# Indexed row gathers on GpSimd: empty list entries left out by a bound on the index instead of reading a row of zeros

## The chip, the cores and the metric

The kernel runs on one core of a Trainium2 chip. The metric is the device time of one execution in microseconds (us). Three runs of the kernel before gave 2388.67 to 2390.73 us, median 2390.31 us.

A core has TensorE (PE), VectorE (DVE), ScalarE (ACT, the activation engine), GpSimd (POOL) and SyncE (SP). Each has its own instruction stream and waits for the others on semaphores. Sixteen DMA engines move data for all of them. Here SP starts the plain transfers and POOL starts the indexed ones.

## The reference, cut to what matters

The input is 16 graphs of 1024 nodes with 64 features each, and one 1024 x 1024 matrix of zeros and ones for each graph. An entry is one with probability 1/256, so a node has about 4 neighbours. Four layers follow each other, each with a layer norm, a ReLU and a residual. Layers 0, 1 and 3 multiply by the (normalised) adjacency matrix. Layer 2 is the one that matters here:

```python
adj_d = _dilate_adj(adj, mask)                     # drops some neighbours of nodes with more than 10
agg = _weighted_nanquantile_agg(x, adj_d > 0)      # per node and feature, over itself and its neighbours:
#   sort their values; 0.25 * quantile(0.25) + 0.5 * quantile(0.5) + 0.25 * quantile(0.75)
out = x + agg
h = relu(out @ W1 + b1);  y = h @ W2 + b2
```

A quantile over neighbours needs their feature rows side by side, so the kernel gathers them by index and sorts them.

## The kernel before, in words

Nodes are held as 8 tiles of 128 (one node per partition). The program works in turns, one graph further in each. In a turn, up to five graphs are at different stages, named by role: **n** (adjacency loaded and cast), **b** (layers 0 and 1), **p** (end of layer 1, neighbour lists, gather), **c** (sort and quantiles of layer 2), **d** (rest of layer 2, layer 3). Graph g is b in turn g, p in turn g+1, c in turn g+2, d in turn g+3. The order of each engine's work in a turn is written out by hand.

**Lists.** DVE makes a list of 8 indices for every node of each tile (`row_list`, L1146), and 16 for up to 128 "wide" nodes, those with 8 or more neighbours (`wide_lists`). `row_numbers` (L1150, L1151) turns them into row numbers. An entry that holds no neighbour gets number N = 1024, and row 1024 of the table in DRAM is zero: the table `h2_rows` has N + P = 1152 rows, and SP writes the last 128 with zeros at the start (L329). SP also stores the layer-2 input of each graph to the table's first 1024 rows (`store_h2`, L313).

**Gather.** `gather` (L388) issues 72 indexed DMAs on POOL for each graph. Each brings one row of 64 floats (256 B) to each of 128 partitions, into the tile `slots`: for each of 8 node tiles the slots 1 to 7 (56 DMAs), then 16 for the wide nodes: columns WIDE_A (slots 0 to 7) and WIDE_B (slots 0 to 7). Slot 0 of the node tiles is the node's own row, which ACT copies in (`own_rows`, L476). The gather is paced: two semaphores alternate, and a DMA is issued only when the one two before it in the same graph has landed (`at_least` at L396, IN_FLIGHT = 2). A gather starts when the graph's numbers are listed (`rows_listed`) and its table is stored; from graph 2 on also when the slots of graph g-2 have been read (`slots_read`).

The slots of even and odd graphs are the first 8 and the last 8 of 24, and the middle 8 are shared for sorting.

**DVE in a turn.** In order: normalisations, the lists of p, `row_numbers(p)`, then the wait for the whole gather of c (L1265), `slow_v(c)`, which loads a flag into a register and branches (L859; the branch is for graphs with more than 128 wide nodes, and these inputs have none), then `sort_1` (L969) to `sort_6`, merging, weighing, `narrow_sum` (which signals `slots_read`, L1065), and the other work of b, c and n.

**ACT in a turn** ends with `feature_rows("agg", c)` and `hidden(c, 0)` (L480). The next turn begins with `deviation("norm0", b)` (L448) and `hidden(d, 1)` (L480).

Of the kernel before, what the change touches and what calls it, by code (L numbers as in the profile page):

```python
# [8 lines left out]
SLOTS = 8  # L9
# [39 lines left out]
def gnn_stack(nc, x_in, adj, nodemask, w_l0, w_l1, b_l1, w1, b1, w2, b2, w_l3, b_l3, out):  # L49
# [4 lines left out]
    B, N, C = x_in.shape  # L54
    P = 128
# [3 lines left out]
    F = T * C  # L59
# [2 lines left out]
    RING = 2  # L62
    COLS = T + 2
    WIDE_A, WIDE_B = T, T + 1
    ROWS = N + P
    GATHERS = (SLOTS - 1) * T + LIST
    IN_FLIGHT = 2

    x_v = x_in.rearrange("b (t p) c -> b p t c", p=P)
    out_v = out.rearrange("b (t p) c -> b p t c", p=P)  # L70
    adj_v = adj.rearrange("b (t p) m -> b t p m", p=P)
    table = [nc.dram_tensor(f"h2_rows{i}", (ROWS, C), f32, kind="Internal").ap() for i in range(2)]

    turns = []
    for i in range(-1, B + 3):
# [15 lines left out]
    with ctx:  # L91
# [6 lines left out]
        def sem(name):  # L98
            return ctx.enter_context(nc.semaphore(name))
# [89 lines left out]
                      for i in range(2)]  # L189
# [16 lines left out]

        const_in, const_pool, const_pe, const_act = [sem(n) for n in ("const_in", "const_pool", "const_pe",
                                                                      "const_act")]
        zero_rows = sem("zero_rows")
        x_loaded = sem("x_loaded")  # L210
        adj_loaded = [sem(f"adj_loaded{i}") for i in range(RING)]
        cast_done = sem("cast_done")
# [11 lines left out]
        flag_ready = sem("flag_ready")  # L224
        gathered = [[sem(f"gathered{i}_{k}") for k in range(IN_FLIGHT)] for i in range(2)]
        slots_read = sem("slots_read")
        wide_summed = sem("wide_summed")
        result_ready = sem("result_ready")
        out_done = sem("out_done")
# [25 lines left out]
        def settle(engine):  # L255
            engine.sem_inc(settled, 1)
# [30 lines left out]
        @block.sync  # L287
        def _(sp):
            for dst, src in [(w_l0_sb[:, :], w_l0), (w_l1_rows[:, :], w_l1), (w1_sb[:, :], w1),
                             (b1_sb[:, :], b1.unsqueeze(1)), (w2_sb[:, :], w2), (w_l3_sb[:, :], w_l3),  # L290
                             (w_l1_sb[C:C + 1, 0:C], b_l1.unsqueeze(0)),
                             (bias_in[:, 0, :], b2.partition_broadcast(3)),
                             (bias_in[:, 1, :], b_l3.partition_broadcast(3)),
                             (mask_raw[:, :], nodemask.rearrange("b (t p) -> (b t) p", p=P))]:
                sp.dma_start(dst, src).then_inc(const_in, 16)

            def load_adjacency(g, tile_range):
                for t in tile_range:
                    k = g * T + t
                    at_least(sp, cast_done, k + 1 - RING)  # L300
                    settle(sp)
                    sp.dma_start(adj_f[:, k % RING, :], adj_v[g, t]).then_inc(adj_loaded[k % RING], 16)

            def load_x(g):
                if g >= 4:
                    sp.wait_ge(out_done, (g - 3) * 16)
                    settle(sp)
                sp.dma_start(tiles(x[g % 4]), x_v[g]).then_inc(x_loaded, 16)

            def store_h2(g):  # L310
                sp.wait_ge(h2_ready, g + 1)
                settle(sp)
                sp.dma_start(table[g % 2][0:N, :].rearrange("(t p) c -> p t c", p=P),  # L313
                             tiles(h2[g % 3])).then_inc(h2_stored[g % 2], 16)

            def store_result(g):
                sp.wait_ge(result_ready, g + 1)
                settle(sp)
                sp.dma_start(out_v[g], tiles(x[g % 4])).then_inc(out_done, 16)

            for turn in turns:
                n, p, d = [turn[role] for role in "npd"]
                if n is not None:
                    load_adjacency(n, range(RING))
                if n == 0:
                    sp.wait_ge(const_pool, 1)
                    settle(sp)
                    for i in range(2):
                        sp.dma_start(table[i][N:ROWS, :], zeros[:, :]).then_inc(zero_rows, 16)  # L329
                if p is not None:  # L330
                    store_h2(p)
                if d is not None:
                    store_result(d)
                if n is not None:
                    load_x(n)
                    load_adjacency(n, range(RING, T))
            sp.wait_ge(out_done, B * 16)
            sp.wait_ge(zero_rows, 32)


        @block.gpsimd
        def _(pool):
# [45 lines left out]
            def gather(g):  # L388
                par = g % 2
                first = row_no[par]  # L390
                earlier = (g // 2) * GATHERS
                issued = [earlier]

                def row(column, s, t):
                    one = gathered[par][issued[0] % IN_FLIGHT]
                    at_least(pool, one, (issued[0] // IN_FLIGHT) * 16)  # L396
                    issued[0] += 1
                    pool.indirect_dma_start(  # L398
                        out=slots[:, slot_of(par, s), t * C:(t + 1) * C], out_offset=None, in_=table[par][:, :],
                        in_offset=bass.IndirectOffsetOnAxis(ap=first[:, column:column + 1], axis=0))\  # L400
                        .then_inc(one, 16)

                pool.wait_ge(rows_listed, g + 1)
                pool.wait_ge(h2_stored[par], (g // 2 + 1) * 16)
                if g == 0:
                    pool.wait_ge(zero_rows, 32)
                if g >= 2:
                    pool.wait_ge(slots_read, g - 1)
                settle(pool)
                for t in range(T):  # L410
                    for s in range(1, SLOTS):
                        row(t * SLOTS + s - 1, s, t)
                row(COLS * SLOTS, 0, WIDE_A)
                for s in range(1, SLOTS):
                    row(WIDE_A * SLOTS + s - 1, s, WIDE_A)
                for s in range(SLOTS):
                    row(WIDE_B * SLOTS + s - 1, s, WIDE_B)
# [7 lines left out]
        def _(act):  # L425
# [36 lines left out]
            def layer1_parts(g, i):  # L462
# [6 lines left out]
                                          ACT.Copy, scale=d1[g % 2][:, 2 * i + t:2 * i + t + 1])  # L469
                last.then_inc(misc_free, 1)  # L470

            def own_rows(g):
                act.wait_ge(h2_ready, g + 1)
                if g >= 2:
                    act.wait_ge(slots_read, g - 1)
                act.activation(slots[:, slot_of(g % 2, 0), 0:F], h2[g % 3][:, :], ACT.Copy).then_inc(h2_in_slot, 1)  # L476

            def hidden(g, i):
                act.wait_ge(misc_full, MISC[f"hid.{i}", g] + 1)
                act.activation(hid_t[:, i * HALF:(i + 1) * HALF], ps_misc[:, :], ACT.Relu,  # L480
                               bias=b1_sb[:, :]).then_inc(misc_free, 1)

            for turn in turns:
                n, b, p, c, d = [turn[role] for role in "nbpcd"]

                def casts(first, last):
                    if n is not None:
                        for t in range(first, last):
                            cast(n, t)

                if b is not None:
                    deviation("norm0", b)
                if d is not None:
                    hidden(d, 1)
                    deviation("norm3", d)
                if p is not None:
                    deviation("norm2", p)
                if d is not None:
                    feature_rows("h3", d)
                if p is not None:  # L500
                    own_rows(p)
                if d is not None:
                    act.wait_ge(misc_full, MISC["lin3", d] + 1)
                    act.activation(z[:, :], ps_misc[:, :], ACT.Copy).then_inc(misc_free, 1)
                if b is not None:
                    feature_rows("h0", b)
                    for t in range(T):
                        adjacency_columns(b, t)
                casts(0, 2)
                if b is not None:  # L510
                    from_tr("select", b, select_t[b % 3][:, :], tr_bank("select", b)[:, :].bitcast(bf16), PAD)
                casts(2, 5)
                if b is not None:
                    deviation("norm1", b)
                    feature_rows("h1", b)
                casts(5, 6)
                if b is not None:
                    layer1_parts(b, 0)
                casts(6, 7)
                if b is not None:  # L520
                    layer1_parts(b, 1)
                casts(7, 8)
                if b is not None:
                    layer1_parts(b, 2)
                if n is not None:
                    degree_roots(n)
                if b is not None:
                    layer1_parts(b, 3)
                if c is not None:
                    feature_rows("agg", c)  # L530
                    hidden(c, 0)


        @block.tensor
# [812 lines left out]
```

## Time and profile before

| | |
|---|---|
| median of three runs | 2390.31 us (2388.67 to 2390.73) |
| profiled execution, its own time | 2391.03 us |
| span of the profiled execution, first to last instruction | 2389.3 us |
| mean granted TensorE clock | 0.704 of full speed |
| busy | DVE 1718.1 us, PE 1407.7 us, POOL 1322.5 us, ACT 468.9 us |
| indexed gathers | 1152 in number (16 graphs x 72) |

The time of a run stands 1.7 us over the span of its profile. "Busy" doesn't count waiting. In the chain of waits each microsecond of the span is put to what the program was waiting for, followed back from the last instruction. A row of the timeline is: start, duration, engine, line, operation, output<-input, and in brackets how long the engine had been idle before and what released it. "issue" stands for time in which the profile shows nothing that the engine waited for.

### The profile page before, as it was taken

To read this page: it belongs to the slowest core of one execution; us is meant where nothing else is said; L and a number is where in the kernel's file an instruction comes from. 1 tells how busy PE (TensorE), PEld (TensorE's weight loads), DVE (VectorE), ACT (ScalarE), POOL (GpSimd) and SP (SyncE) were. 2 spreads that over 40 slices of the span, in tenths; PEclk is the share of its full clock that TensorE was granted. 3 is DMA by queue.
4 is the path that set the end of the run, shared out by engine and by line. 5 is a ranking of instruction groups with operands and counts; after the bars stand their busy time and mean duration, and the time that the engine had idled before them with its cause. 6 is when DMAs were issued, how large, how long until landed. Compare 5 with 4: busy or idle time off the path is not lost.

```text
span 2389.3 us, 48175 instructions
## 1 busy us (share of the span) xinstructions
PE 1407.7 (59%) x20789; PEld 1119.3 (47%) x20789; DVE 1718.1 (72%) x2475; ACT 468.9 (20%) x868; POOL 1322.5 (55%) x1190
## 2 busy tenths in 40 slices
PE   2666167574765767475765757475666647472404
PEld 1555146363654646364654646364545536361303
DVE  1456396977879696977879696877869697777344
ACT  3231120312122120312122120312212131110000
POOL 1025665656565565666665665666565665666620
PEclk9777567677676767677776767677677767775555
DMA  3222132313222232313223232312223131111110
GB/s 101 72 62 52 23 88 26 96 25 71 47 47 74 34 89 26 95 25 70 47 42 79 33 88 25 92 29 58 59 33 88 25 79 25 24 20 27 21 14 5
DMA packets 106544, 121.61 MB, mean 51 GB/s; under 512 B 71326, under 2 KB 71454, under 8 KB 106270
## 3 DMA queue, kind: packets, MB, share of 16 engines
q0 software_dynamic: 36864, 37.82, 13.3%
q1 hardware_dynamic: 69406, 79.95, 11.1%
q8 instruction: 194, 3.18, 0.5%
q14 instruction: 80, 0.66, 0.1%
HBM read 109.23 MB, written 8.45 MB: 49 GB/s over the span
## 4 chain that ended last, share of the span: by engine, by line
DMA 65%; POOL 12%; issue 10%; DVE 7%; PE 5%; ACT 1%; DVEq 0%; POOLq 0%; ACTq 0%; SPq 0%
DMA slots<-h_rows,row_no 64%; POOL slots L398 12%; PE ps_prod L591 1%; DVE slots L970 1%; DMA adj_f<-in_adj 1%; PE ps_misc L578 1%; DVE slots L969 1%; PE ps_tr L570 0%; DVE lists L1146 0%; PE ps_misc L814 0%; DVE slots L1048 0%; ACT adj_n L455 0%; PE ps_prod L794 0%; PE ps_misc L767 0%; PE ps_key L662 0%
## 5 line engine op out<-in xcount | busy, mean ns | idle before, releaser
L398 POOL DMA_INDIRECT slots<-h_rows,row_no x1152 | 1312.1, 1139 | 970.3 <-DMA slots<-h_rows,row_no 718.8
L591 PE MATMUL ps_prod<-mid,adj_t 128*128 128x64 bf16 x3584 | 412.4, 203 | 0.0
L591 PE MATMUL ps_prod<-low,adj_t 128*128 128x64 bf16 x3584 | 411.6, 203 | 0.0
L969 DVE TENSOR_TENSOR slots<-slots 128x1280 f32<-128x1280 f32 (+1 forms) x96 | 196.6, 2048 | 238.2 <-issue 230.1
L591 PEld LDWEIGHTS ps_prod<-mid,adj_t 128*128 128x128 bf16 x3584 | 354.8, 105 | 0.0
L591 PEld LDWEIGHTS ps_prod<-low,adj_t 128*128 128x128 bf16 x3584 | 354.4, 105 | 0.0
L591 PE MATMUL ps_prod<-y,adj_t 128*128 128x64 bf16 x2688 | 295.3, 200 | 0.0
L591 PEld LDWEIGHTS ps_prod<-y,adj_t 128*128 128x128 bf16 x2688 | 257.5, 102 | 0.0
L1146 DVE MAX8 lists<-ps_key 128x8 f16<-128x1024 f32 x128 | 157.8, 1233 | 61.0 <-PE ps_key L666 43.9
L622 PE MATMUL ps_key<-adj_n,select 128*128 128x512 f16 x256 | 87.4, 518 | 184.9 <-DVEq L1106 184.9
L970 DVE TENSOR_TENSOR slots<-slots 128x1280 f32<-128x1280 f32 (+1 forms) x96 | 195.9, 2041 | 0.0
L570 PE MATMUL ps_tr<-ident_f,h 128*64 128x128 f32 x256 | 60.0, 415 | 228.3 <-DVEq L1300 200.1
L455 ACT ACTIVATE adj_n<-adj_f 128x1024 f16<-128x1024 f32 x128 | 134.6, 1053 | 301.4 <-PE ps_key L626 246.2
L434 ACT ACTIVATE adj_t<-ps_tr 128x1024 bf16<-128x1024 f16 x128 | 121.8, 1027 | 263.8 <-PE ps_tr L559 263.8
L814 PE MATMUL ps_misc<-w_l_sb,h_t 65*128 65x256 f32 x256 | 132.7, 674 | 61.4 <-ACT g_l L468 50.6
L434 ACT ACTIVATE h_t<-ps_tr 64x512 f32<-64x512 f32 x128 | 72.3, 586 | 433.9 <-PE ps_tr L570 433.6
L570 PEld LDWEIGHTS ps_tr<-ident_f,h 128*64 128x64 f32 x256 | 41.3, 172 | 237.8 <-issue 230.8
L622 PEld LDWEIGHTS ps_key<-adj_n,select 128*128 128x128 bf16 x256 | 31.3, 127 | 235.7 <-DVEq L1106 187.4
L448 ACT ACTIVATE stat<-stat,eps_col 128x8 f32<-128x8 f32 x64 | 19.2, 300 | 607.7 <-DVEq L953 607.7
L578 PE MATMUL ps_misc<-w_l_sb,h_t 64*128 64x64 f32 x512 | 101.8, 378 | 56.7 <-ACT h_t L434 56.7
L814 PEld LDWEIGHTS ps_misc<-w_l_sb,h_t 65*128 65x128 f32 x256 | 75.1, 323 | 114.8 <-ACT g_l L468 85.1
L578 PEld LDWEIGHTS ps_misc<-w_l_sb,h_t 64*128 64x128 f32 x512 | 96.2, 286 | 67.9 <-ACT h_t L434 67.9
(210 smaller groups left out, 3580.7 us busy)
## 6 DMA issues: line engine op xcount, KB each, us to landing
adj_f<-in_adj SPq DMA_DIRECT2D x128, 512.0 KB
slots<-h_rows,row_no POOLq DMA_INDIRECT x1152
x<-in_x SPq DMA_DIRECT2D x16, 256.0 KB, 3.1
h_rows<-h SPq DMA_DIRECT2D x16, 256.0 KB, 3.1
out<-x SPq DMA_DIRECT2D x16, 256.0 KB, 3.1
y<-in_L_gnn_W SPq DMA_DIRECT2D x1, 64.0 KB
w_sb<-in_L_gnn_W SPq DMA_DIRECT2D x2, 32.0 KB
h_rows<-zeros SPq DMA_DIRECT2D x2, 32.0 KB, 1.5
```

Of the source, the lines that this page charges most:

```text
L398: pool.indirect_dma_start(out=slots[:, slot_of(par, s), t * C:(t + 1) * C], out_offset=None, in_=table[par][:, :], in_offset=bass.Indirect ...
L434: act.activation(dst, view, ACT.Copy, scale=scale).then_inc(tr_free, 1)
L448: act.activation(s_std, s_var, ACT.Sqrt, bias=eps_col[:, :], scale=1.0 / C).then_inc(std_ready, 1)
L455: act.activation(adj_n[:, t * N:(t + 1) * N], adj_f[:, k % RING, :], ACT.Copy, accum_out=deg[:, t:t + 1]).then_inc(cast_done, 1)
L570: last = nc.tensor.transpose(tr_bank(f"{name}.{i}", g)[0:C, t * P:(t + 1) * P], src[:, tt * C:(tt + 1) * C], ident_f[:, :])
L578: last = nc.tensor.matmul(ps_misc[:, t * C:(t + 1) * C], h_t[0:C, t * P:(t + 1) * P], w_sb[:, :], start=True, stop=True)
L591: last = nc.tensor.matmul(ps_prod[:, t * C:(t + 1) * C], block_t, part(j), start=(j == 0 and k == 0), stop=(j == T - 1 and k == 2))
L622: nc.tensor.matmul(dst[:, half * HALF:(half + 1) * HALF], select[:, t, :], adj_n[:, t * N + half * HALF:t * N + (half + 1) * HALF], start= ...
L814: last = nc.tensor.matmul(ps_misc[:, t * 4 * C:(t + 1) * 4 * C], h_t[:, tt * P:(tt + 1) * P], w_l1_sb[:, :], start=True, stop=True)
L969: st.done(v.tensor_tensor(low_to, first, second, ALU.min))
L970: step(v.tensor_tensor(high_to, first, second, ALU.max))
L1146: step(v.max(out=lists[:, t * SLOTS:(t + 1) * SLOTS], in_=read_key(f"row{t}", g)))
```

## The change

Three edits belong together. The gather gets a bound: row numbers over 1023 are not fetched and nothing is written to their slot. The table loses its 128 rows of zeros, and with them SP's two stores and the waits on `zero_rows`. And because a slot whose entry is empty now keeps what it held, ACT writes zeros over the free slots of graph b at the end of its turn (`clear_slots`), one turn ahead of its gather: once over 128 elements per partition (columns WIDE_A and WIDE_B of slot 0) and once over 4480 (7 slots of 10 columns of 64). POOL waits for `slots_cleared` in place of `slots_read`; ACT now waits for `slots_read` before it clears.

```diff
-    ROWS = N + P
-    table = [nc.dram_tensor(f"h2_rows{i}", (ROWS, C), f32, kind="Internal").ap() for i in range(2)]
+    table = [nc.dram_tensor(f"h2_rows{i}", (N, C), f32, kind="Internal").ap() for i in range(2)]
...
-                if n == 0:
-                    sp.wait_ge(const_pool, 1)
-                    settle(sp)
-                    for i in range(2):
-                        sp.dma_start(table[i][N:ROWS, :], zeros[:, :]).then_inc(zero_rows, 16)
...
                     pool.indirect_dma_start(
                         out=slots[:, slot_of(par, s), t * C:(t + 1) * C], out_offset=None, in_=table[par][:, :],
-                        in_offset=bass.IndirectOffsetOnAxis(ap=first[:, column:column + 1], axis=0))\
-                        .then_inc(one, 16)
+                        in_offset=bass.IndirectOffsetOnAxis(ap=first[:, column:column + 1], axis=0),
+                        bounds_check=N - 1, oob_is_err=False).then_inc(one, 16)
...
-                if g == 0:
-                    pool.wait_ge(zero_rows, 32)
-                if g >= 2:
-                    pool.wait_ge(slots_read, g - 1)
+                pool.wait_ge(slots_cleared, g + 1)
...
+            def clear_slots(g):
+                par = g % 2
+                if g >= 2:
+                    act.wait_ge(slots_read, g - 1)
+                own = slot_of(par, 0)
+                others = slots[:, SLOTS * 2:SLOTS * 3 - 1, :] if par else slots[:, 1:SLOTS, :]
+                act.activation(slots[:, own, F:COLS * C].rearrange("p (t c) -> p t c", c=C),
+                               zeros[:, :].unsqueeze(1).to_broadcast([P, 2, C]), ACT.Copy)
+                act.activation(others.rearrange("p s (t c) -> p (s t) c", c=C),
+                               zeros[:, :].unsqueeze(1).to_broadcast([P, (SLOTS - 1) * COLS, C]), ACT.Copy)\
+                   .then_inc(slots_cleared, 1)
...
                 if c is not None:
                     feature_rows("agg", c)
                     hidden(c, 0)
+                if b is not None:
+                    clear_slots(b)
```

The bound is held in a register of POOL, and the program as built has a register move ahead of each of the 1152 gathers for it. Nothing else is added to POOL's stream and nothing changes its place.

ACT at the end of a turn and the start of the next, before (the names are those of the program; `merged` is the tile in which `hidden` writes):

```order
115 L434 ACTIVATE h_t<-ps_tr 64x512 [waits tr_full] x2
116 L480 ACTIVATE merged<-ps_misc,b_sb 128x512 [waits misc_full]
117 L448 ACTIVATE stat<-stat,eps_col 128x8 [waits var_ready]
118 L480 ACTIVATE merged<-ps_misc,b_sb 128x512 [waits misc_full]
119 L448 ACTIVATE stat<-stat,eps_col 128x8 [waits var_ready] x2
120 L434 ACTIVATE h_t<-ps_tr 64x512 [waits tr_full] x2
```

The same place in the changed kernel (its lines have other numbers):

```order
121 L424 ACTIVATE h_t<-ps_tr 64x512 [waits tr_full] x2
122 L483 ACTIVATE merged<-ps_misc,b_sb 128x512 [waits misc_full]
123 L469 ACTIVATE slots<-zeros 128x128 [waits slots_read]
124 L471 ACTIVATE slots<-zeros 128x4480
125 L438 ACTIVATE stat<-stat,eps_col 128x8 [waits var_ready]
126 L483 ACTIVATE merged<-ps_misc,b_sb 128x512 [waits misc_full]
```

Two instructions stand between the last of one turn and the first of the next; the first of them waits for `slots_read`.

## Rows read from the trace of the kernel before

**Rows 1.** The page: busy time of the engines; the chain by line.

```profile
PE 1407.7 (59%) x20789; PEld 1119.3 (47%) x20789; DVE 1718.1 (72%) x2475; ACT 468.9 (20%) x868; POOL 1322.5 (55%) x1190
...
DMA slots<-h_rows,row_no 64%; POOL slots L398 12%; PE ps_prod L591 1%; DVE slots L970 1%; DMA adj_f<-in_adj 1%; PE ps_misc L578 1%; DVE slots L969 1%; PE ps_tr L570 0%; DVE lists L1146 0%; PE ps_misc L814 0%; DVE slots L1048 0%; ACT adj_n L455 0%; PE ps_prod L794 0%; PE ps_misc L767 0%; PE ps_key L662 0%
```

**Rows 2.** The gather's line: durations in ns, then its engine's idle time.

```profile
L398 POOL DMA_INDIRECT slots<-h_rows,row_no x1152: 938/944/3385, 148.4 to 2295.0; - x192
...
  DMA slots<-h_rows,row_no: 718.8, 843
  DVEq L1152: 135.3, 2
  issue: 116.2, 307
```

**Rows 3.** Groups of instructions on POOL: busy, mean ns.

```profile
L398 POOL DMA_INDIRECT slots<-h_rows,row_no x1152 | 1312.1, 1139 | 970.3 <-DMA slots<-h_rows,row_no 718.8 <-DVEq L1152 135.3 <-issue 116.2
```

**Rows 4.** Busy time by stretch, before any sorting; DVE is the third engine, POOL the last.

```profile
148.00:270.00 122.00, 70.01 (x1077) 56.75 (x1077) 53.89 (x97) 31.13 (x53) 66.09 (x67) 0.71 0.28 58
```

**Rows 5.** Timeline of POOL, graph 8: slots 2 on of tile 7, end of WIDE_B.

```profile
1317.48 0.94 POOL L398 DMA_INDIRECT slots<-h_rows,row_no  x1 [0.79 <-DMA slots<-h_rows,row_no]
1318.80 0.94 POOL L398 DMA_INDIRECT slots<-h_rows,row_no  x1 [0.38 <-DMA slots<-h_rows,row_no]
1320.19 0.94 POOL L398 DMA_INDIRECT slots<-h_rows,row_no  x1 [0.45 <-DMA slots<-h_rows,row_no]
1321.55 0.94 POOL L398 DMA_INDIRECT slots<-h_rows,row_no  x1 [0.42 <-DMA slots<-h_rows,row_no]
...
1346.01 0.94 POOL L398 DMA_INDIRECT slots<-h_rows,row_no  x1 [1.29 <-DMA slots<-h_rows,row_no]
1347.37 1.40 POOL L398 DMA_INDIRECT slots<-h_rows,row_no  x1 [0.42 <-DMA slots<-h_rows,row_no]
1349.74 0.94 POOL L398 DMA_INDIRECT slots<-h_rows,row_no  x1 [0.97 <-DMA slots<-h_rows,row_no]
1351.59 0.94 POOL L398 DMA_INDIRECT slots<-h_rows,row_no  x1 [0.90 <-DMA slots<-h_rows,row_no]
1353.52 0.94 POOL L398 DMA_INDIRECT slots<-h_rows,row_no  x1 [0.99 <-DMA slots<-h_rows,row_no]
```

**Rows 6.** Timeline of DVE: list's end L1151, first sort step L969.

```profile
246.05 0.20 DVE L1151 TENSOR_SCALAR row_no<-row_no_f 128x81 int32<-128x81 f32 x1
285.14 2.83 DVE L969 TENSOR_TENSOR slots<-slots 128x2560 f32<-128x2560 f32 x1 [38.89 <-issue]
...
1225.56 2.83 DVE L969 TENSOR_TENSOR slots<-slots 128x2560 f32<-128x2560 f32 x1 [9.20 <-issue]
...
1351.86 0.20 DVE L1151 TENSOR_SCALAR row_no<-row_no_f 128x81 int32<-128x81 f32 x1
...
2161.24 0.20 DVE L1151 TENSOR_SCALAR row_no<-row_no_f 128x81 int32<-128x81 f32 x1
2173.27 2.83 DVE L969 TENSOR_TENSOR slots<-slots 128x2560 f32<-128x2560 f32 x1 [11.83 <-issue]
2302.22 2.83 DVE L969 TENSOR_TENSOR slots<-slots 128x2560 f32<-128x2560 f32 x1 [50.42 <-issue]
```

**Rows 7.** Waits of DVE: us in total, times, longest.

```profile
DVE slots L969 <- issue: 230.1, 16, 50.4
```

**Rows 8.** Timeline of ACT, where the zeros will stand.

```profile
1297.99 0.69 ACT L480 ACTIVATE merged<-ps_misc,b_sb 128x512 f32<-128x512 f32 x1 [1.21 <-PE ps_misc L683]
1306.46 0.30 ACT L448 ACTIVATE stat<-stat,eps_col 128x8 f32<-128x8 f32 x1 [7.78 <-DVEq L953]
```

**Rows 9.** ACT's groups by form: busy, mean ns.

```profile
L455 ACT ACTIVATE adj_n<-adj_f 128x1024 f16<-128x1024 f32 x128 | 134.6, 1053 | 301.4 <-PE ps_key L626 246.2 <-DMA adj_f<-in_adj 55.2
L476 ACT ACTIVATE slots<-h 128x512 f32<-128x512 f32 x16 | 10.1, 630 | 21.1 <-DVEq L1253 21.1
```

**Rows 10.** The chain of waits where graph 8's gather begins.

```profile
1218.18 0.04 POOLq L256
```

More of the change, by code:

```diff
@@ L208, in gnn_stack @@
                                                                       "const_act")]
-        zero_rows = sem("zero_rows")
         x_loaded = sem("x_loaded")
@@ L226, in gnn_stack @@
         slots_read = sem("slots_read")
+        slots_cleared = sem("slots_cleared")
         wide_summed = sem("wide_summed")
@@ L337, in _ @@
             sp.wait_ge(out_done, B * 16)
-            sp.wait_ge(zero_rows, 32)
         @block.gpsimd
```

## The prediction, made before the changed kernel ran

> **What bounds the kernel now.** I read the chain of waits first. It puts 64% of the span to the landing of the gather's transfers and 12% to POOL issuing them, while the busiest engine, DVE, is busy for 1718.1 us of 2389.3 [rows 1]. So the bound is a serial chain, issue and landing in turn, and not an engine's load.
>
> The gather's own line comes next. Its 1152 issues run from 148.4 to 2295.0 us. POOL waited for DVE's lists 135.3 us in two pieces, which is the wait before the first gather and hardly any other; the rest of its idle time is 718.8 us for its own transfers and 116.2 us of "issue" [rows 2]. The gathers therefore follow each other without a pause, 2295.0 - 148.4 over 1151 steps = 1.865 us per gather, 134.3 us per graph. An issue takes 944 ns in the median [rows 2] and 1139 in the mean [rows 3]. The excess, 1312.1 - 1152 x 0.944 = 225 us, 14.0 per graph, comes with the sorting on DVE: before the first sort an issue takes 66.09 / 67 = 0.986 us [rows 4].
>
> Then who waits at the other end. DVE stands before its first sort step 230.1 us in 16 waits [rows 7]: 38.9 for graph 0, 50.4 for graph 15, 11.8 before that, and 129.0 in the 13 between, 9.9 each [rows 6]. Such a wait has a part that no gather can shorten: between the last issue at 2295.05 [rows 2] and the sort at 2302.22 [rows 6] lie 7.17 us, of which 0.94 is the issue and 2.8 the landing of an empty gather (next paragraph). The rest, 3.4 us, is the flag loaded into a register and the branch. From the sort's start to the next list DVE needs 1352.06 - 1225.56 = 126.5 us [rows 6]; over the 13 middle turns it comes to 125 us. So DVE's own cycle is about 125.2 + 3.4 = 128.6 us against the gather's 134.3. This is the main number: however fast the gather becomes, a middle turn can lose no more than 9.9 - 3.4 = 6.5 us.
>
> **The gather with fewer rows.** Counting on the reference's inputs, 55% of the 9216 entries of a graph are empty. By slot 1 to 7 of a node tile 119, 110, 91, 67, 41, 21 and 7 of 128 partitions have a neighbour; WIDE_A has about 52 in each slot, WIDE_B 52, 23, 9 and then practically none. All empty entries read the same 256 bytes, row 1024. Now the trace. Because of the pacing, the time from an issue's end to the start of the issue two later shows how long it took to land. For slot 2 of tile 7 that is 1320.19 - 1318.42 = 1.77 us, for slot 3 1.81; for slots 3, 4 and 5 of WIDE_B, all empty, 1349.74 - 1346.95 = 2.79, 2.82 and 2.84 [rows 5]. Empty gathers land about 1.0 us later than nearly full ones, though they move the same bytes. The likeliest reason is that 128 reads meet on one row. Skipping takes away just these reads.
>
> The Trainium skill speaks against this part: "DMA: Bandwidth & Descriptors", section "Anatomy of one DMA — SWDGE (gpsimd) path", puts the fixed part of a small transfer, most of it the receipt of the last write, at about 2 us whatever its size. By that rule skipping rows leaves the landing as it is, and the time would stay. The trace agrees for the full gathers and disagrees for the empty ones.
>
> I take the nearly full value for all, 1.8 to 2.0 us. Two in flight then give a step of (0.94 + 1.8 to 2.0) / 2 = 1.37 to 1.47 us, and a graph 72 x 1.37 to 1.47 + 14 = 113 to 120 us. The floor is an issue and the shortest gap after it, 0.94 + 0.38 less what the pacing adds; I use 1.25 us per step, 104 us per graph. The ceiling is no gain in landing, 134.3.
>
> **The cost of the bound on POOL.** No row shows a gather with a bound. From below: the same 944 ns, or less, since 55% of the descriptors are not made; in proportion that would be 0.94 x 0.45 = 0.42 us. From above: twice 944 ns, as if the indices were gone through a second time. I take 0.94 to 1.1, near the only row there is. The register move is of the size of a register or semaphore instruction, 0.04 us [rows 10]; it stands ahead of the wait for the landing and lies beside it, and costs 72 x 0.04 = 3 us per graph if nothing hides it, still inside POOL's slack of 128.6 - 120. What decides is whether a step stays under (128.6 - 14) / 72 = 1.59 us; with a landing of 1.9 that is an issue of up to 1.28 us, 0.34 over today's.
>
> **The zeros on ACT.** Two points give ACT's rate: 630 ns for 512 elements, 1053 for 1024 [rows 9], so 0.83 ns per element and 0.21 us at the start; 4480 elements take 3.9 us and 128 take 0.3, together 4.2 us per turn. They start when `hidden(c, 0)` ends at 1298.68 and end near 1302.9; the next work, the norm's square root, is released at 1306.46 [rows 8]. Cost nothing, with 3.6 us to spare. The new wait for `slots_read` is met long before: DVE gives it ahead of the sum that `hidden` needs. Behind it on ACT stand that square root and `hidden(d, 1)`, for which DVE and PE would wait. POOL's wait for `slots_cleared` is met some 50 us before the list. Without this cover the price is 4.2 x 16 = 67 us.
>
> **The zero rows on SP.** Two stores of 32 KB and a wait, all before 148 us while POOL waits for lists: nothing.
>
> **The sum**, against the span of 2389.3 us:
> - Graph 0: last issue at 148.4 + 71 x 1.42 = 249.2 (no sorting yet), landing and flag 6.2 after it, so the sort starts at 255.4 and not 285.14. But the list of graph 1 ends at 246.25 [rows 6], before that: 29.7 us gained.
> - The 13 middle turns: 129.0 - 13 x 3.4 = 84.8 us.
> - Graph 15: its gather starts when its list ends, not at the end of the one before. From the list (2161.44) to the sort (2302.22) are 140.8 us now [rows 6]; then 0.3 + 71 x 1.42 + 14 + 6.2 = 121.3. Gained: 19.5 us. DVE's own work in that turn, 2302.22 - 50.42 - 2173.27 = 78.5 us, is shorter.
> - The 87.1 us after the last sort's start stay.
>
> Together 134 us: the span 2255, the run 2257. I expect some of it to go to small things, since waits of DVE for PE and ACT (10 to 12 us per turn, inside the 125.2) do not shrink with the turn, and the stretched issues may now fall more upon the sort; I keep 8 us for that. **Forecast: 2265 us.** The profiled run and the median of before differ by 0.7 us, which changes nothing.
>
> With the floor of 1.25 us per step: graph 0 gives 285.14 - 249.7 = 35.4 (list, then flag), the middle 84.8, graph 15 31.6, in all 152: 2239 us.
>
> **Rivals.**
> 1. *The bound makes each issue longer* (the other side). Place: POOL, 1152 times in series. It decides from a step of 1.67 us on (134.3 - 14 over 72), an issue of about 1.37 us, where issue and shortest gap alone fill the step. Halfway to the doubling, 1.41 us, a step is 1.71, a graph 137.1, 2.8 more each: 2391 + 45 = 2436 us. At the doubling a step is 1.88 + 0.3 = 2.18, a graph 171, and 2391 + 16 x 36.7 = 2978 us. For: the step has only 0.3 us to give. Against: the indices are loaded and turned into addresses already, and fewer descriptors are written. The Trainium skill ("GPSIMD Engine Reference", section "Elementwise — side-by-side cycle accounting") gives about 12 cycles per element for a branch that depends on data; by my estimate from it, with the 128 indices shared by two cores at 1.2 GHz, that is 0.64 us, an issue of 1.58 and some 2630 us. No row shows it.
> 2. *Skipped entries are still transferred or waited for.* If only the table's hot row goes but each entry keeps a transfer of its own, or the landing is all receipt, steps stay near 1.67 + 14/72 and the time near 2391 us. For: a gather of nearly full slots still needs 1.8 us. Against: the 1.0 us between full and empty.
> 3. *The bound costs a little and the landing gives a little*: a step of 1.60 to 1.66, 2300 to 2385 us.
> 4. *The zeros are not covered*, 2265 + up to 67 = 2332 us. Against: 3.6 us to spare in the row.
>
> **Chances.** 56% for the forecast (2239 to 2300), 7% for rivals 3 and 4, 12% for rival 2, 25% for rival 1, of which 8% lie up to 2450. The range 2238 to 2450 leaves out 17% above and few below. The likeliest case alone has 2239 to 2300. A measurement of this kernel tells 0.2%, about 5 us, from no change: faster 0.63, same 0.11, slower 0.26.
>
> **What would show it.** Right: DVE's wait before the first sort step falls to some 3.4 us in the middle turns and the chain of waits goes through DVE and PE; POOL waits for the list (L1151's signal) in every turn; the gather's issue stays near 0.94 us, and its landing no longer depends on the slot. Queue 0 moves about 17 MB in place of 37.8. Wrong: a median issue over 1.3 us (rival 1); 0.94 us with landings of 2.8 us for empty slots (rival 2); a square root on ACT that starts late (rival 4).

## The result and the profile after

The changed kernel takes 2469.64 us (median of nine runs, 2464.93 to 2487.19). The kernel before, timed with it, took 2391.67 us. The ratio is 1.0334, 95% interval 1.0304 to 1.0364: 3.3% slower. The forecast was 2265 us, faster, with a range up to 2450; it was wrong in sign, and the time lies outside the range. The profile shown below is of an execution that took 2480.03 us.

The page of the changed kernel, busy time and the chain by engine and by line, to be held against [rows 1]:

```profile
PE 1410.9 (57%) x20789; PEld 1124.1 (45%) x20789; DVE 1718.6 (69%) x2475; ACT 533.5 (22%) x900; POOL 1398.4 (56%) x1190
...
DMA 46%; issue 27%; POOL 18%; DVE 3%; PE 3%; ACT 1%; POOLq 1%; DVEq 0%; ACTq 0%; SPq 0%
DMA slots<-h_rows,row_no 45%; POOL slots L391 18%; PE ps_prod L596 1%; DMA adj_f<-in_adj 1%; POOLq L391 1%; DVE slots L975 0%; DVE slots L974 0%; PE ps_misc L583 0%; PE ps_tr L575 0%; PE ps_misc L819 0%; ACT adj_n L445 0%; PE ps_prod L799 0%; DVE lists L1151 0%; PE ps_tr L564 0%; PE ps_misc L688 0%
```

The chain by engine of the kernel before was:

```profile
DMA 65%; POOL 12%; issue 10%; DVE 7%; PE 5%; ACT 1%; DVEq 0%; POOLq 0%; ACTq 0%; SPq 0%
```

The gather is still the chain. But the landing's share fell from 64% to 45%, and "issue", time in which nothing is seen to be waited for, rose from 10% to 27%. A queue instruction of POOL on the gather's line, POOLq L391, is new in it.

The page's row of the indexed transfers' queue, first of the kernel before and then of the changed one (packets, MB, share of 16 engines' time):

```profile
q0 software_dynamic: 36864, 37.82, 13.3%
```

```profile
q0 software_dynamic: 36864, 18.89, 4.3%
```

Half of the bytes are gone, and two thirds of the DMA engines' time. The number of packets stayed. So skipping does what it says.

The gather's line in the changed kernel, to be held against [rows 2]:

```profile
L391 POOLq MOVE  x1152: 29/29/29, 148.2 to 2384.6; - x192
L391 POOL DMA_INDIRECT slots<-h_rows,row_no x1152: 991/997/3387, 149.0 to 2385.3; - x192
its engine sat idle before it (us, times) until:
  DMA slots<-h_rows,row_no: 559.9, 450
  issue: 289.4, 701
  DVEq L1157: 135.4, 1
```

An issue grew by 53 ns, 944 to 997. The wait for landings shrank from 718.8 to 559.9 us, and idle time without a seen cause grew from 116.2 to 289.4 us. The issues run over 2236 us: 139.9 us per graph against 134.3.

Where that idle time is, the chain of waits shows step by step (start, duration, what). First before, where graph 8's gather begins:

```profile
1219.59 3.98 DMA slots<-h_rows,row_no
1223.57 0.26 issue
1223.83 2.84 DMA slots<-h_rows,row_no
```

Then the changed kernel, in the wide columns of the same graph:

```profile
1376.98 3.41 DMA slots<-h_rows,row_no
1380.39 0.02 issue
1380.42 0.03 POOLq L391
1380.45 0.70 issue
1381.15 2.38 DMA slots<-h_rows,row_no
1383.53 0.02 issue
1383.55 0.03 POOLq L391
1383.58 0.70 issue
1384.29 2.41 DMA slots<-h_rows,row_no
```

Before, the next gather starts 0.26 us after a landing. In the changed kernel the landing releases the register move, and 0.70 us later the gather starts: 0.76 us. The program as built says why. `at_least` (the wait) is written ahead of the gather; the register move that the gather brings with it is the next instruction, and the wait is put on it.

The time from an issue's end to the start two later, less these 0.26 and 0.76 us, gives the landing itself. Medians over the 16 graphs, worked out from the starts of the gathers, in us from the issue's end:

| landing | before | changed |
|---|---|---|
| slot 2 of tiles 5 to 7 (nearly full) | 1.51 | 1.56 |
| slot 7 of tiles 5 to 7 (nearly empty) | 2.55 | 1.36 |
| WIDE_B slot 5 (empty) | 2.69 | 1.33 |

Landings fell as forecast, by 1.2 to 1.4 us for empty gathers. Waiting for one got 0.5 us dearer. In the 14 graphs between the first and the last, a gather takes 133.7 us from its first to its last issue before, and 140.0 us in the changed kernel.

### The profile page after: what moved, and what is told of

The parts are those of the page before. It is cut to its first block, busy times and chain, and to the rows that moved or that the text cites. A ratio compares the mean times of both kernels' runs of the same rounds, so it can differ in the third digit from the quotient of the medians.

```text
span 2478.3 us, 49356 instructions
## 1 busy us (share of the span) xinstructions
PE 1410.9 (57%) x20789; PEld 1124.1 (45%) x20789; DVE 1718.6 (69%) x2475; ACT 533.5 (22%) x900; POOL 1398.4 (56%) x1190
## 3 DMA queue, kind: packets, MB, share of 16 engines
q0 software_dynamic: 36864, 18.89, 4.3%
## 4 chain that ended last, share of the span: by engine, by line
DMA 46%; issue 27%; POOL 18%; DVE 3%; PE 3%; ACT 1%; POOLq 1%; DVEq 0%; ACTq 0%; SPq 0%
DMA slots<-h_rows,row_no 45%; POOL slots L391 18%; PE ps_prod L596 1%; DMA adj_f<-in_adj 1%; POOLq L391 1%; DVE slots L975 0%; DVE slots L974 0%; PE ps_misc L583 0%; PE ps_tr L575 0%; PE ps_misc L819 0%; ACT adj_n L445 0%; PE ps_prod L799 0%; DVE lists L1151 0%; PE ps_tr L564 0%; PE ps_misc L688 0%
## 5 line engine op out<-in xcount | busy, mean ns | idle before, releaser
L391 POOL DMA_INDIRECT slots<-h_rows,row_no x1152 | 1388.0, 1205 | 984.6 <-DMA slots<-h_rows,row_no 559.9
L1151 DVE MAX8 lists<-ps_key 128x8 f16<-128x1024 f32 x128 | 157.8, 1233 | 61.2 <-PE ps_key L671 44.1
```

What stands on the lines that cost most here:

```text
L391: pool.indirect_dma_start(out=slots[:, slot_of(par, s), t * C:(t + 1) * C], out_offset=None, in_=table[par][:, :], in_offset=bass.Indirect ...
L1151: step(v.max(out=lists[:, t * SLOTS:(t + 1) * SLOTS], in_=read_key(f"row{t}", g)))
```

## The experiments

Theory A: the register move between wait and gather costs 0.5 us per landing waited for, and that turned the gain round. Theory B: the bound itself makes issue or landing slow.

**The bound in one register.** The changed kernel, without the move:

```diff
-                        bounds_check=N - 1, oob_is_err=False).then_inc(one, 16)
+                        bounds_check=bound, oob_is_err=False).then_inc(one, 16)
...
+            bound = pool.to_reg(N - 1)
             for turn in turns:
```

> The changed kernel with the bound held in one register for the whole program, so no register move stands ahead of a gather and the wait for a landing is on the gather itself. Theory A (the move carries the wait, and the time from a landing to the next issue grew from 0.26 to 0.76 us): that time is back at 0.26 us, a graph's gather takes under 128 us, DVE sets the pace, and the run takes about 2275 us (2250 to 2310). Theory B (the bound itself makes issue and landing slow, whoever carries the wait): the time stays near 2465 us.

Measured: 2276.82 us, ratio to before 0.9564 (0.9525 to 0.9602). A holds and B falls: the same skipping with the same bound is 4.4% faster than before. The gather of a middle graph takes 122.3 us in place of the 140.0 with the move, so it now ends before DVE asks for it. Its chain by engine, its idle rows of POOL on the gather's line, and its waits of DVE before the first sort:

```profile
DVE 48%; PE 23%; issue 12%; DMA 10%; POOL 5%; ACT 2%; DVEq 1%; POOLq 0%; ACTq 0%; SPq 0%
```

```profile
  DMA slots<-h_rows,row_no: 403.8, 591
  DVEq L1158: 215.2, 14
  issue: 184.8, 547
```

```profile
DVE slots L975 <- issue: 115.7, 16, 33.6
```

The chain goes through DVE and PE, and POOL waits for DVE's list in nearly every turn, as the prediction said they would. DVE's timeline in a middle turn, to be held against [rows 6]:

```profile
1298.88 0.20 DVE L1157 TENSOR_SCALAR row_no<-row_no_f 128x81 int32<-128x81 f32 x1
1302.89 2.83 DVE L975 TENSOR_TENSOR slots<-slots 128x2560 f32<-128x2560 f32 x1 [3.80 <-issue]
...
1428.48 0.20 DVE L1157 TENSOR_SCALAR row_no<-row_no_f 128x81 int32<-128x81 f32 x1
1432.51 2.83 DVE L975 TENSOR_TENSOR slots<-slots 128x2560 f32<-128x2560 f32 x1 [3.82 <-issue]
```

The turn is 129.6 us, of which 3.8 is the wait that no gather shortens; the prediction put it down to the flag and the branch.

**The move in front of the wait.** The same register written anew ahead of each gather:

```diff
+                    pool.reg_mov(bound, N - 1)
                     at_least(pool, one, (issued[0] // IN_FLIGHT) * 16)
```

> The changed kernel with the register move kept ahead of each of the 1152 gathers, but in front of the wait for the landing, so that the gather carries the wait. Theory A: the move runs during the wait and costs nothing, about 2280 us (2255 to 2320). A variant of A in which a move costs the same wherever it stands: about 2465 us. Theory B: about 2465 us.

Measured: 2279.09 us, ratio 0.9571 (0.9532 to 0.9609). The 1152 moves are all there, and the time is 2 us over that of the kernel without them. It is their place behind the wait that costs, not their number.

**A bound that nothing is over.** On the kernel before, with the move and then without:

```diff
-                        in_offset=bass.IndirectOffsetOnAxis(ap=first[:, column:column + 1], axis=0))\
-                        .then_inc(one, 16)
+                        in_offset=bass.IndirectOffsetOnAxis(ap=first[:, column:column + 1], axis=0),
+                        bounds_check=ROWS - 1, oob_is_err=False).then_inc(one, 16)
```

> The kernel before with a bound of 1151 on the index, which no index is over: nothing is skipped, the zero rows are read as before, nothing is cleared on ACT, and the register move stands between wait and gather. Theory A: landings as before (2.5 us for empty slots) and 0.5 us more from a landing to the next issue, which is 0.25 us per step where landings set the step, about 18 us per graph: about 2680 us (2600 to 2720). Theory B with the cost in the bound: 2465 to 2500 us, with the landings longer.

Measured: 2656.32 us, ratio 1.1158 (1.1114 to 1.1203), as theory A had it.

```diff
...
+                        bounds_check=bound, oob_is_err=False).then_inc(one, 16)
...
+            bound = pool.to_reg(ROWS - 1)
```

> As the run with a bound that nothing is over, but with the bound in one register and no move. This shows the cost of the bound alone. Theory A: an issue of 997 ns in place of 944, 0.03 to 0.05 us per step, so 2420 us (2400 to 2450). Theory B: close to the run with the moves, over 2460 us.

Measured: 2410.66 us, ratio 1.0133 (1.0090 to 1.0176), again as theory A had it. The two chains side by side, with the move and without:

```profile
1224.15 0.02 issue
1224.18 0.03 POOLq L398
1224.21 0.70 issue
1224.91 3.48 DMA slots<-h_rows,row_no
```

```profile
1220.49 0.26 issue
1220.75 3.31 DMA slots<-h_rows,row_no
1224.06 0.26 issue
1224.32 3.43 DMA slots<-h_rows,row_no
```

Only the move differs between these two kernels, and the difference is 2656.3 - 2410.7 = 245.7 us, 0.213 us per gather. It is less than half of 0.5 because two are in flight, so two waits lie side by side, and because not every gather waits. The bound alone costs 1.3%; its issue takes 997 ns, as in the changed kernel. With that the change can be taken apart: bound +19 to +32 us (2410.7 against 2391.7 and 2379.1, the medians of the kernel before as timed with the changed kernel and with this one), move behind the wait +246, skipping with its zeros 2469.6 - 2656.3 = -187. Each piece starts where the last one ends, so that they add up to the whole change proves nothing. And their sizes depend on the order. Where entries are skipped, the same move costs 2469.6 - 2276.8 = 193 us (184 by the two ratios to the kernel before), about 12 per graph, though the gather of a middle graph grows by 17.7 us: without the move DVE sets the pace at 129.6 us, and a gather of 122.3 can't use the rest. Skipping without the move brings 2410.7 - 2276.8 = 134 us.

**Empty entries over 128 rows of zeros.** The kernel before; one operation more on DVE per graph:

```diff
...
+            numbers(own_no[:, :], [[0, 1]], 0, 1)
...
-                step(v.tensor_scalar(row_no[g % 2][:, :], row_no_f[:, :], float(N), None, ALU.add))
+                step(v.tensor_scalar(free_no[:, :], lists[:, :], 0.0, own_no[:, :], ALU.is_le, ALU.mult))
+                step(v.scalar_tensor_tensor(row_no[g % 2][:, :], row_no_f[:, :], float(N), free_no[:, :], ALU.add,
+                                            ALU.add))
```

> The kernel before, no bound, nothing skipped, but an empty entry of partition p reads row 1024 + p of the 128 rows of zeros in place of all reading row 1024 (one more DVE operation of about 0.2 us per graph). Theory C (empty gathers land late because 128 reads meet on one row): landings of empty slots fall from 2.8 to 1.8 us, DVE sets the pace and the time is near that of the bound in one register, 2280 us (2265 to 2300). Rival: the late landing belongs to something else about these gathers, and only leaving rows out helps: 2380 to 2395 us.

Measured: 2282.74 us, ratio 0.9554 (0.9509 to 0.9600). Theory C holds. From an issue's end to the start two later the median in slot 5 of WIDE_B is 1.80 us, where it was 2.95 before; that is a landing of 1.54 in place of 2.69. The queue moves all its bytes and takes little more than half of its time of before:

```profile
q0 software_dynamic: 36864, 37.82, 7.5%
```

So the empty gathers were slow because their reads met on one row of 256 B; how the chip serves such reads, and how many rows of zeros would be enough, no run shows. Giving each partition its own row of zeros brings as much as leaving the reads out, without a bound, a register or zeros on ACT.

**Three in flight**, with the bound in one register:

```diff
-    IN_FLIGHT = 2
+    IN_FLIGHT = 3
```

> The bound in one register, and three gathers in flight in place of two. If DVE sets the pace in the middle turns, only the first and the last graph gain, 110 us to about 100 us each: 2255 us (2245 to 2270). If a deeper pace makes the issues collide with the transfers or with DVE, 2277 us or more.

Measured: 2258.42 us, ratio 0.9455 (0.9410 to 0.9499). The gain over two in flight lies in the first and the last graph, where DVE waits longest for a gather; in graph 0 first and last issue stand 97.3 us apart in place of 112.9.

**No zeros on ACT** from graph 2 on (free slots keep old values), with the bound in one register:

```diff
+                if g >= 2:
+                    act.sem_inc(slots_cleared, 1)
+                    return
```

> The bound in one register, and from graph 2 on ACT writes no zeros (that part of the computation is left out: free slots keep old values). It prices the 4.2 us of ACT per turn. The zeros are hidden: the same time as with them, 2277 us within 5. If they delay the next turn's square root or the copy of h: up to 60 us faster.

Measured: 2280.63 us, ratio 0.9547 (0.9498 to 0.9595), 4 us over the kernel with the zeros, whose runs lie within its own 2275.46 to 2284.31. The zeros cost nothing that these runs can tell. In the changed kernel's timeline of ACT they take the 0.30 and 3.93 us that were worked out:

```profile
1340.13 0.69 ACT L483 ACTIVATE merged<-ps_misc,b_sb 128x512 f32<-128x512 f32 x1 [1.21 <-PE ps_misc L688]
1340.72 0.30 ACT L469 ACTIVATE slots<-zeros 128x128 f32<-128x128 f32 x1
1340.92 3.93 ACT L471 ACTIVATE slots<-zeros 128x4480 f32<-128x4480 f32 x1
1348.82 0.30 ACT L438 ACTIVATE stat<-stat,eps_col 128x8 f32<-128x8 f32 x1 [3.97 <-DVEq L958]
```

ACT stands idle for 3.97 us between the zeros and the square root, where [rows 8] have 7.78.

**The changed kernel with three in flight**, the move where it was:

```diff
-    IN_FLIGHT = 2
+    IN_FLIGHT = 3
```

> The changed kernel as it is, register move carrying the wait, but with three gathers in flight. Theory A: the 0.5 us is lost only where POOL stands waiting for a landing. With three in flight a landing is mostly there before it is asked for, the move runs beside the issue before it, and a step nears the 1.30 us of issue and shortest gap: 2290 us (2260 to 2340). Rival: the move ahead of a gather costs its 0.5 us whether the landing is waited for or not: over 2430 us.

Measured: 2262.24 us, ratio 0.9466 (0.9420 to 0.9512). One number makes the slower kernel 5.3% faster than before, although all 1152 moves still stand behind their waits. POOL's idle time on this line shows it:

```profile
L391 POOLq MOVE  x1152: 29/29/29, 147.3 to 2167.1; - x192
...
  DVEq L1157: 332.6, 14
  DMA slots<-h_rows,row_no: 222.3, 523
  issue: 211.8, 615
```

The landings are waited for 222.3 us in place of 559.9. Of the 1136 gaps between two gathers of the same graph 1015 are the shortest there is, 0.3 us, where 392 were with two in flight. A landing that is there when it is asked for costs no 0.5 us.

**Only the pace, and the pace with the other ways.** The kernel before, with nothing but IN_FLIGHT = 3:

> The kernel before with nothing changed but three gathers in flight in place of two; all empty entries read row 1024. If the landing of 2.5 us is only a latency, a third gather hides it: 0.94 + 2.5 + 0.3 over three is under the 1.25 us of an issue, and the time is 2260 us (2250 to 2280). If the meeting of the reads on one row is a rate (one row served at a time), more in flight does not help the empty gathers: 2320 to 2390 us.

Measured: 2261.04 us, ratio 0.9472 (0.9437 to 0.9507). The time was as the latency has it. At the end of a gather, where all five in a row are empty, the landing still shows. Where the pacing holds nothing back, 1.56 us pass from an issue's end to the start two later; the nearly full slot 2 of the node tiles has 1.83 in the median, and the empty slot 5 of WIDE_B has 2.36. The idle time before slots 5, 6 and 7 of WIDE_B grows from 0.31 to 0.56 and 0.71 us. And the queue of the indexed transfers is busier than with two in flight (13.3%), with the same bytes:

```profile
q0 software_dynamic: 36864, 37.82, 17.0%
```

So the reads on one row do get slower as more of them are under way, but the empty stretches are too short for it to matter. The spread rows with IN_FLIGHT = 3:

> The kernel before with the empty entries spread over the 128 rows of zeros and three gathers in flight in place of two, no bound. If only the pace and the landing matter, a step nears 0.94 + 0.31 us and the time is that of the bound in one register with three in flight, 2258 us (2245 to 2275). If DMA engines loaded with twice the bytes land later, 2270 us or more.

Measured: 2254.34 us, ratio 0.9445 (0.9410 to 0.9480). And the bound in one register with IN_FLIGHT = 4:

> The bound in one register and four gathers in flight. With three the gather already ends before DVE wants it in the middle turns, and issue with its shortest gap (1.30 us) is the floor, so the time stays at 2258 us within 5. If a deeper pace fills the rings or makes issues longer, 2265 us or more.

Measured: 2254.23 us, ratio 0.9449 (0.9413 to 0.9485). POOL waits for a landing 3.5 us in all there, in six places. These two are the fastest kernels of the study, 5.5% under before; the kernel with the bound in one register and three in flight (4 us more) was timed on another chip, so its place is not sure. The kernel before with three in flight is 7 us slower than the spread rows with three, timed beside it, and the runs of the two don't overlap.

## Why the prediction was wrong

**What bounds the kernel: right.** A chain of issue and landing at 134.3 us per graph, with DVE close behind it. DVE's own cycle was put at 128.6 us; with the bound in one register a turn is 129.6. The fixed part of DVE's wait was put at 3.4 us and is 3.8 to 4.0 in most middle turns.

**Skipping shortens the landing: right.** Empty gathers land 1.2 to 1.4 us earlier. That 128 reads meet on one row was argued then; the spread rows show it. The Trainium skill's "DMA: Bandwidth & Descriptors", section "Anatomy of one DMA — SWDGE (gpsimd) path", has a fixed cost that a small transfer pays whatever its size. Once the shared row is gone the trace agrees that bytes matter little: the landings of the table above and of the spread rows take 1.3 to 1.6 us, with nothing to fetch or with nearly all. The section's figure is about 2 us; measured are 1.3 to 1.6 from the issue's end and, with the issue, 2.3 to 2.5, and the measurement decides. The 2.7 us that a shared row makes of a landing go against a cost that nothing changes. Of the entries half are skipped (18.89 of 37.82 MB), not 55% as counted. The count left out that wide nodes have entries in the narrow lists too, 52 x 7 = 364 a graph, which brings it to 51%; the rest was not traced.

**The bound on POOL: right in size, for the wrong stake.** 0.94 to 1.1 us was taken for an issue, 0.997 measured. Rival 1, which held a quarter of the chance and most of what lay on the slow side, asked only whether the issue gets longer. At 997 ns it does not decide anything. The sign came out as rival 1 had it, by another mechanism.

**The zeros on ACT: right.** 4.2 us, hidden.

**The step that failed** is this one: "it stands ahead of the wait for the landing and lies beside it, and costs 72 x 0.04 = 3 us per graph if nothing hides it". The move stands behind the wait, and it costs not its own 0.03 us but what follows it, 0.70 us to the start of the gather, where 0.26 were between landing and gather before. In the changed kernel that is 193 / 16, about 12 us per graph in place of 0 to 3, and 245.7 / 16 = 15.4 where nothing is skipped. With the move ahead of the wait, as the sentence had it, the kernel takes 2279.09 us, and without it 2276.82; the forecast was 2265.

The wait's place could have been read before the run: in the text of `gather` the wait is written ahead of the call, and the register move comes out of the call. A step of 1.67 us has two waits in it per pair of gathers, so 0.5 us more per landing is 0.25 us per step, and 72 x 0.25 = 18 us per graph would have turned the forecast round. But the 0.5 us itself stands in no row of the kernel before; what could be read there is that the move would carry the wait. A cost of 0.04 us was taken for the instruction, and none for the handing over from a semaphore through it.

**What is left, sizes of the sum.** The sum without its 8 us for small things was 2257, 20 under the kernel without the move. Ten of them are the step of graph 0: 1.42 us were taken, and it took 112.9 / 71 = 1.59, so its sort starts at 265.5 and not at 255.4. Its issues take 1.04 us in the mean and not 0.94. From an issue's end to the start two later the median is 1.77 us, near the 1.9 that was taken, but the mean is 2.14. Most of the rest are the waits of the 13 middle turns, 51.5 us together where 13 x 3.4 = 44.2 were taken. The sum also has a slip: the 11.8 us that DVE waits before graph 14's sort are in none of its terms. At 3.4 us for what stays they would have given 8.4 us more, and the wait fell to 6.2. That the 8 us kept for small things about balance this slip is luck.

## What to carry to other kernels

Where a wait is on the chain, look at which instruction carries it. A register move for one constant, put between the wait and the gather that it guards, was paid once per landing waited for, and by the time up to the next start and not by its own duration. Other instructions and other engines were not tried. Put the constant in a register once, or write it before the wait. And before work is taken out of a paced chain of small transfers, try one more in flight: here that alone gave 5.3%, and left 4 us to the place of the move (2262.24 against 2258.42) and 7 us to the shared row (2261.04 against 2254.34).

## What the runs showed of the hardware that was not expected

- A register move that carries the wait holds the gather behind it back: 0.70 us from its end to the gather's start, against 0.26 us from a landing to a gather that carries the wait itself, and against 0.30 us between gathers where nothing is waited for.
- 128 descriptors that read one row of 256 B in DRAM: the queue's share of the DMA engines' time fell from 13.3% to 7.5% when each partition read a row of its own, bytes and packets alike. With three in flight the shared row took 17.0% and the rows of their own 7.4%.
- An indexed transfer of which every entry is over the bound still lands 1.33 us after its issue's end in the median, and skipped entries leave the number of packets as it was (36864).
- A bound makes an issue 53 ns longer, whether half of the entries or none are over it (944 to 997 ns both times).
- What stays open: why 0.70 us pass behind the move. It is the same with and without skipping; no run told a start-up of the gather with a register operand apart from a queue that had run dry. In the kernel with the bound in one register a gather has the same operand and starts after 0.26 us or 0.30, so the operand alone is not it.
